# Mamba stage: state rows four apart, low part of du on GpSimd, double taps, one image in an odd and one in an even tile

## What was changed

The state rows `da` of the four images lie 4 elements apart and start 2 in, where they lay 1 apart; `xrstd`, `u` and `drelu` start 2 elements in. The low part of du moves from VectorE at step 5 to GpSimd at step 6. `xn` has a row block of its own for each image: one half of the partitions holds the image, the other half the same image one position later, so that one TensorE product takes two taps, and two products do what four did. ScalarE writes both halves, one image at step 12 of an odd tile ("shift0"), the other at step 9 of an even tile ("shift1"), where it wrote both images together at step 12 of an odd tile.

```diff
--- before.py
+++ after.py
@@ -36,20 +36,20 @@
 STEPS = H - 1
 
 
-PE_AT = {0: ["tap0", "tap1", "last3"], 1: ["tap2"], 2: ["tap3"], 3: ["z", "step0"], 4: ["project"],
+PE_AT = {0: ["tap0", "last3"], 1: ["tap2"], 3: ["z", "step0"], 4: ["project"],
          6: ["dt", "bc0"], 7: ["step1"], 8: ["sum0"], 10: ["conv0", "conv1", "conv2", "lnc"],
          11: ["conv3", "conv4", "over", "sum1"], 12: ["bc1"], 13: ["lnv"], 15: ["conv5", "sum2"]}
-ACT_AT = {5: ["high", "silu", "u", "z", "exp", "evacuate"], 6: ["relu"], 8: ["dt"], 9: ["bc0"],
-          10: ["line0", "dt2"], 11: ["lnc"], 12: ["shift"], 14: ["bc1", "lnv"], 15: ["line1", "convolved"]}
-DVE_AT = {2: ["gate"], 5: ["low"], 6: ["row0"], 9: ["row1"], 14: ["log"],
+ACT_AT = {5: ["high", "silu", "u", "z", "exp", "evacuate"], 6: ["relu"], 8: ["dt"], 9: ["bc0", "shift1"],
+          10: ["line0", "dt2"], 11: ["lnc"], 12: ["shift0"], 14: ["bc1", "lnv"], 15: ["line1", "convolved"]}
+DVE_AT = {2: ["gate"], 6: ["row0"], 9: ["row1"], 14: ["log"],
           15: ["ln_sum"]}
-POOL_AT = {0: ["delta_u"], 3: ["times_rstd"], 14: ["delta"]}
+POOL_AT = {0: ["delta_u"], 3: ["times_rstd"], 6: ["low"], 14: ["delta"]}
 SP_AT = {1: ["copy"], 8: ["copy_u"], 5: ["ln_load"], 14: ["weights"]}
 
 
 ACT_FIRST = {0: ["shift_first"], 1: ["dt_first"], 2: ["log_first"], 9: ["high"]}
-DVE_FIRST = {5: ["log_first"], 10: ["low"]}
-POOL_FIRST = {4: ["delta_first"], 5: ["delta_u"]}
+DVE_FIRST = {5: ["log_first"]}
+POOL_FIRST = {4: ["delta_first"], 5: ["delta_u"], 10: ["low"]}
 PE_FIRST = {4: ["over_first"]}
 SP_FIRST = {5: ["ln_load"], 9: ["copy", "copy_u"]}
 
@@ -65,6 +65,9 @@
 LEAD = {"du": 3, "decay": 2, "drive": 1, "load": 6, "pool_load": 9, "pool_drive": 3}
 
 POOLED = (3, 7, 11, 15)
+
+
+SKEW, STRIDE = 2, 4
 
 TASKS = [{"tap0": "u"}.get(n, n) for j in range(16) for n in PE_AT.get(j, ())
          if n[:2] in ("bc", "ln", "z", "dt") or n in ("tap0", "over")]
@@ -124,7 +127,7 @@
 
         bn = sb(ctx, "bn", [P, 24])
         wc = sb(ctx, "wc", [P, ncc])
-        wtap = sb(ctx, "wtap", [P, 2, 4, P])
+        wtap = sb(ctx, "wtap", [P, 2, 2, P])
         wdt = sb(ctx, "wdt", [P, P])
         nega = sb(ctx, "nega", [P, UN])
         lw = sb(ctx, "lw", [P, 6, P])
@@ -162,12 +165,12 @@
             xcen = sb(m, "xcen", [P, 2, T])
             xsq = sb(m, "xsq", [P, 2, T])
             xvar = sb(m, "xvar", [P, T])
-            xrstd = sb(m, "xrstd", [P, 2, T])
-            xn = sb(m, "xn", [P, PAIRS, 3 + 2 * T])
-            u = sb(m, "u", [P, 4, T])
+            xrstd = sb(m, "xrstd", [P, 2, 2 * SKEW + T])[:, :, SKEW:SKEW + T]
+            xn = sb(m, "xn", [P, N, 3 + 2 * T])
+            u = sb(m, "u", [P, 4, 2 * SKEW + T])[:, :, SKEW:SKEW + T]
             sz = sb(m, "sz", [P, 4, T])
             dabs = sb(m, "dabs", [P, T])
-            drelu = sb(m, "drelu", [P, T])
+            drelu = sb(m, "drelu", [P, 2 * SKEW + T])[:, SKEW:SKEW + T]
             dexp = sb(m, "dexp", [P, T])
             dln = sb(m, "dln", [P, T])
             dw = sb(m, "dw", [P, T])
@@ -176,7 +179,7 @@
             parts = sb(m, "parts", [P, 2, 2, T], F32R)
             seld = sb(m, "seld", [P, UN, P], F32R)
             bsp = sb(m, "bsp", [P, 2, 2, T])
-            da = sb(m, "da", [P, UN, T + N])
+            da = sb(m, "da", [P, UN, T + SKEW + STRIDE * (N - 1) + 2])
             dsp = sb(m, "dsp", [P, 2, T])
             yg = sb(m, "yg", [P, T])
             xpad3 = sb(m, "xpad3", [P, N, H + 2, HALF + 1])
@@ -444,10 +447,14 @@
         def span(buf, a, n, back):
             return buf[:, a + n - 1:a - 1 if a else None:-1] if back else buf[:, a:a + n]
 
+        def left(i):
+
+            return SKEW + STRIDE * (N - 1 - i)
+
         def elements(j, n, tile):
 
             i, kt = place(tile)
-            lo = N - 1 - i + (kt + 1) % 2
+            lo = left(i) + (kt + 1) % 2
             return da[:, j:j + n, lo:lo + T]
 
         def drives(bank, lo=1, hi=T + 1):
@@ -472,10 +479,10 @@
             i, kt = place(tile)
             if k == 0:
                 wait_bank(pe, ("u", tile))
-                pe.wait_ge(S["xn_ready"], tile // 2 + 1)
-            mm = pe.matmul(tmp_bank(("u", tile)), wtap[:, i % 2, k, :], span(xn[:, i // 2], kt % 2 * T + k, T, kt % 2),
-                           start=(k == 0), stop=(k == 3))
-            if k == 3:
+                pe.wait_ge(S["xn_ready"], tile + 1)
+            mm = pe.matmul(tmp_bank(("u", tile)), wtap[:, i % 2, k // 2, :], span(xn[:, i], kt % 2 * T + k, T, kt % 2),
+                           start=(k == 0), stop=(k == 2))
+            if k == 2:
                 mm.then_inc(S["tmp_done"], 1)
 
         def pe_task(pe, name, n):
@@ -483,7 +490,8 @@
             out_ = tmp_bank((name, n))
             if name == "z":
                 i, kt = place(n)
-                mm = pe.matmul(out_, wcs("gate_in", i % 2, P), span(xn[:, i // 2], kt % 2 * T + 3, T, kt % 2),
+                own = slice(C * (i % 2), C * (i % 2) + C)
+                mm = pe.matmul(out_, wcs("gate_in", i % 2, P)[own], span(xn[own, i], kt % 2 * T + 3, T, kt % 2),
                                start=True, stop=True)
             elif name == "dt":
                 pe.wait_ge(S["u_ready"], n + 1)
@@ -527,7 +535,7 @@
                 a.copy(bsp[:, n % 2, int(name[2:]), :], src).then_inc(S["bc_ready"], 1)
             elif name == "lnc":
 
-                since(a, "xn_ready", n - 1)
+                since(a, "xn_ready", 2 * (n - 1))
                 a.activation(xsq[:, n % 2, :], src, ACT.Square).then_inc(S["squared"], 1)
                 a.copy(xcen[:, n % 2, :], src).then_inc(S["centred"], 1)
             else:
@@ -559,7 +567,7 @@
             g.wait_ge(S["rstd"], n + 1)
             g.tensor_tensor(xcen[:, n % 2, :], xcen[:, n % 2, :], xrstd[:, n % 2, :], ALU.mult).then_inc(S["scaled"], 1)
 
-        def ln_shift(a, n):
+        def ln_shift(a, n, which=(0, 1)):
 
 
             a.wait_ge(S["scaled"], n + 1)
@@ -571,11 +579,16 @@
                 before = max(m for m in range(n) if norm_place(m) == (p, kt - 2))
                 a.wait_ge(S["out_mm"], 2 * before + 2)
             k = kt % 2 * T + 3
-            if kt % 2:
-
-                a.activation(xn[:, p, 0:3], xcen[:, n % 2, T - 3:T], ACT.Identity, bias=vec_c(1), scale=vec_c(0))
-            a.activation(xn[:, p, k:k + T], xcen[:, n % 2, :], ACT.Identity, bias=vec_c(1), scale=vec_c(0))\
-                .then_inc(S["xn_ready"], 1)
+            for half in (place(2 * n + e)[0] % 2 for e in which):
+                own = slice(C * half, C * half + C)
+                for rows, on in ((own, 0), (slice(C - C * half, P - C * half), 1)):
+                    if kt % 2:
+
+                        a.activation(xn[rows, 2 * p + half, 0:3 - on], xcen[own, n % 2, T - 3 + on:T], ACT.Identity,
+                                     bias=vec_c(1)[own], scale=vec_c(0)[own])
+                    done = a.activation(xn[rows, 2 * p + half, k - on:k - on + T], xcen[own, n % 2, :], ACT.Identity,
+                                        bias=vec_c(1)[own], scale=vec_c(0)[own])
+                done.then_inc(S["xn_ready"], 1)
 
         def log_one_plus(a, n):
             a.wait_ge(S["d_exp"], n + 1)
@@ -623,9 +636,9 @@
             since(a, "du_spread", driven(n - 1, -1))
             a.copy(parts[:, n % 2, 0, :], dlt[:, 1, :]).then_inc(S["high"], 1)
 
-        def low_part(v, n):
-            v.wait_ge(S["high"], n + 1)
-            v.tensor_tensor(parts[:, n % 2, 1, :], dlt[:, 1, :], parts[:, n % 2, 0, :].bitcast(F32), ALU.subtract).then_inc(S["split"], 1)
+        def low_part(e, n):
+            e.wait_ge(S["high"], n + 1)
+            e.tensor_tensor(parts[:, n % 2, 1, :], dlt[:, 1, :], parts[:, n % 2, 0, :].bitcast(F32), ALU.subtract).then_inc(S["split"], 1)
 
         def copy_delta(sp, n):
 
@@ -712,7 +725,7 @@
             else:
                 v.wait_ge(S["dbu_done"], driven(n, j))
             i, kt = place(n)
-            bank, lo = j % 4, N - 1 - i
+            bank, lo = j % 4, left(i)
             h = da[:, j, lo:lo + T + 1]
             if kt == 0:
                 start, a, d = 0.0, h[:, 1:], drives(bank)
@@ -757,14 +770,15 @@
         def project_out(pe, n):
 
             i, kt = place(n)
-            p, k = i // 2, 3 + kt % 2 * T
+            k = 3 + kt % 2 * T
+            own = slice(C * (i % 2), C * (i % 2) + C)
             pe.wait_ge(S["y_gated"], n + 1)
             since(pe, "out_evac", n * 2)
             for odd, lo in ((1, 0), (0, C)):
                 o = ps[lo:lo + C, O_BANK, 0:T // 2]
                 y = yg[:, T - 1 - odd:None if odd else 0:-2] if kt % 2 else yg[:, odd:T:2]
                 pe.matmul(o, wcs("proj_out", 0, C), y, start=True, stop=False)
-                mm = pe.matmul(o, wcs("residual", i % 2, C), xn[:, p, k + odd:k + T:2], start=False, stop=True)
+                mm = pe.matmul(o, wcs("residual", i % 2, C)[own], xn[own, i, k + odd:k + T:2], start=False, stop=True)
             mm.then_inc(S["out_mm"], 1)
 
 
@@ -1126,7 +1140,7 @@
```

(38 more changed lines are left out.)

## What the kernel has to compute

```python
xn = (xf - mu) / jnp.sqrt(var + EPS) * ln_g + ln_b
chunks = xn.reshape(B, L, 4, C // 4).transpose(2, 0, 1, 3).reshape(4 * B, L, C // 4)
...
xz = jnp.einsum('gld,ed->gle', x, in_proj_w)
xi, z = jnp.split(xz, 2, axis=-1)
xc = conv1d(xi, conv_w)                  # D_CONV = 4 taps, causal, per channel
u = jax.nn.silu(xc + conv_b)
dt, Bm, Cm = jnp.split(jnp.einsum('gld,ed->gle', u, x_proj_w), ...)
delta = jax.nn.softplus(dt @ dt_proj_w.T + dt_proj_b)
h = h * exp(delta * A) + (delta * u) * Bm    # scan over L = 56 * 56, 16 states
y = (h * Cm).sum(states) + u * D
y = y * jax.nn.silu(z)
out = chunks + jnp.einsum('gld,ed->gle', y, out_proj_w)
```

## Where the time went without the edit

| | us |
|---|---|
| Time, median of 3 (range) | 1540.71 (1538.82 to 1542.34) |
| The profiled execution's own time, and its span | 1540.31, 1538.3 |
| Window 640 to 1300 us, inside the Mamba stage: TensorE busy | 636.25 |
| VectorE busy | 651.00 |
| GpSimd busy | 594.17 |
| ScalarE busy | 525.70 |
| GpSimd product with C (L736), usual durations | 1.77 in one half of the tiles, 2.10 in the other |

### One profiled run, no edit

One profiled execution on the slowest core, in us unless ns is written; L12 is line 12 of the kernel. 1 busy time (PEld: TensorE's weight loads), 2 busy tenths in 40 slices (PEclk: granted clock), 3 DMA queues, 4 the chain that ended last, 5 costly groups with the idle time before them and its releaser, 6 DMA issues.

```text
span 1538.3 us, 35060 instructions; the slowest of 8 cores (1531.9 to 1538.3 us)
## 1 busy us (share of the span) xinstructions
PE 1492.2 (97%) x13990; PEld 1176.0 (76%) x13990; DVE 1192.5 (78%) x1911; ACT 766.0 (50%) x1344; POOL 635.1 (41%) x411
## 2 busy tenths in 40 slices
PE   8999999999999998889899999999999998999999
PEld 8999999999999995344455555555555554899999
DVE  6777777776555556899999999999999999433444
ACT  0000000244343324787878787888878785354322
POOL 0000000000000000889888899889899888300000
PEclk9999999999999999999999999999999999999999
DMA  6845545245322311898879887898888887000001
GB/s 195 267 174 197 194 175 198 81 116 158 104 84 88 102 45 52 192 241 216 208 180 218 221 210 201 214 224 208 209 204 220 205 230 211 3 4 5 5 33 60
DMA packets 123347, 236.59 MB, mean 154 GB/s; under 512 B 26544, under 2 KB 109872, under 8 KB 123184
## 3 DMA queue, kind: packets, MB, share of 16 engines
q1 hardware_dynamic: 118288, 207.73, 50.5%
q10 hardware_dynamic: 4896, 26.62, 4.3%
HBM read 190.95 MB, written 43.35 MB: 152 GB/s over the span
## 4 chain that ended last, share of the span: by engine, by line
PE 49%; PEld 18%; DVE 15%; issue 12%; ACT 3%; DMA 1%; POOL 1%; DVEq 0%; PEldq 0%; SPq 0%; ACTq 0%; POOLq 0%
PE ps L282 18%; PEld ps L282 18%; PE ps L951 14%; DVE ps L699 7%; DVE da L727 5%; PE ps L799 3%; PE ps L747 3%; PE ps L476 2%; PE ps L676 2%; PE ps L677 2%; PE ps L498 1%; ACT da L689 1%; DVE parts L628 1%; DMA dsp<-delta_copy 1%; DVE da L725 1%
## 5 line engine op out<-in xcount | busy, mean ns | idle before, releaser
L282 PE MATMUL ps<-xparts,signs 128*128 128x392 f32 x3072 | 568.4, 347 | 5.5 <-DVE xparts L306 3.3
L282 PEld LDWEIGHTS ps<-xparts,signs 128*128 128x128 f32 x3072 | 566.5, 189 | 7.5 <-DVE xparts L306 4.0
L736 POOL TENSOR_TENSOR room<-da,bsp 128x896 f32<-128x896 f32 x224 | 442.1, 1977 | 67.7 <-DVE da L725 48.4
L727 DVE TENSOR_TENSOR_SCAN da<-da,ps 128x449 f32<-128x449 f32 (+1 forms) x336 | 355.5, 1072 | 3.2 <-ACT da L689 3.2
L1404 POOL MEMSET seld<- 128x2048 f32 x1 | 1.8, 1812 | 586.5 <-DVEq L193 586.5
L326 DVE BATCH_NORM_STATS2 stats<-ps 128x6 f32<-128x392 f32 x256 | 144.8, 567 | 103.2 <-PE ps L282 103.2
L689 ACT ACTIVATE da<-da,nega 128x448 f32<-128x448 f32 x336 | 211.9, 661 | 13.4 <-DMA da<-delta_copy 12.7
L699 DVE TENSOR_TENSOR ps<-ps,bsp 128x448 f32<-128x448 f32 x336 | 204.3, 608 | 11.8 <-PE ps L677 11.8
L676 PE MATMUL ps<-parts,seld 128*128 128x448 f32 x336 | 183.7, 547 | 18.5 <-DVE da L727 16.9
L971 DVE SCALAR_TENSOR_TENSOR pv<-ps,R 128x56 f32<-128x56 f32 (+1 forms) x394 | 95.3, 242 | 131.2 <-PE ps L951 127.9
L951 PE MATMUL ps<-pv,early 128*64 128x56 f32 x6600 | 193.3, 220 | 0.6 <-ACT pv L1001 0.6
(11 more groups left out here) (142 smaller groups left out, 1579.2 us busy)
## 6 DMA issues: line engine op xcount, KB each, us to landing
da<-delta_copy SPq DMA_DIRECT2D x336, 224.0 KB, 5.9
xpad<-in_x_pairs SPq DMA_DIRECT2D x31, 841.0 KB, 4.5
da<-delta_u_copy SPq DMA_DIRECT2D x112, 224.0 KB, 5.7
dsp<-delta_copy SPq DMA_DIRECT2D x112, 224.0 KB, 5.7
y_pairs<-yout ACTq DMA_DIRECT2D x30, 784.0 KB, 4.3
yin<-y_pairs SPq DMA_DIRECT2D x30, 784.0 KB, 4.4
delta_copy<-dlt SPq DMA_DIRECT2D x28, 224.0 KB, 2.4
delta_u_copy<-dlt SPq DMA_DIRECT2D x28, 224.0 KB, 7.2
```

The costliest lines, as they stand in the source:

```text
L282: mm = pe.matmul(ps[:, b * QT + q, 0:QN], signs[:, layer, kx * 2 + ab, :], xparts[:, b, part, q * QR + ab:q * QR + ab + QR, kx:kx + W], st ...
L727: v.tensor_tensor_scan(a, a, d, start, ALU.mult, ALU.add).then_inc(S["scan_done"], 1)
L736: g.tensor_tensor(prod[:, j % 8:j % 8 + 2, :], elements(j, 2, n), bsp[:, n % 2, 1:2, :].to_broadcast([P, 2, T]), ALU.mult).then_inc(S["pro ...
```

## A guess before measuring

VectorE was taken as the Mamba stage's limit, ScalarE in 12 even tiles. 16 tiles 0.9 us shorter (-14 us), the 12 about 0.9 us longer (+11 us) and 0.7 us off the start gave 1537 us, range 1522 to 1551.

## On the chip

Run time went up by 1.1%.

The changed kernel takes 1556.32 us (median of 5, lowest 1556.04), against 1540.71 us: ratio 1.011, 95% interval 1.0097 to 1.0123. It is 15.6 us slower, where 1537 us was forecast, and lies above the forecast range. The profiled execution has a span of 1554.5 us.

A forecast was written before the change was run, and what follows sets the result against it.

The forecast's parts named there:

- The term of the waits for TensorE: In the Mamba stage, fewer taps remove some of the waits for TensorE, about 0.3 us a tile.
- The burst: ScalarE's new writes in even tiles, directly ahead of the decays of steps 12 to 14: 1.6 us in the mean.
- the short writes: Two short writes on ScalarE on top of the two new ones, in half of the even tiles: about 0.55 us.
- the 0.6 us of waits for TensorE: In even tiles, waits for TensorE hidden behind ScalarE's new writes, taken off the tile's growth: 0.6 us.
- the forecast of -3.7 us: Whole kernel: -14 us from 16 tiles, +11 us from 12 even tiles, about 0.7 us off the start.

## Looking back

### Why the prediction was wrong

The main cause of the slowdown is the place of the second image's write on ScalarE, step 9 of each even tile, between the decays of steps 11 and 12. With that write alone moved to step 3, where ScalarE had been idle for 3.56 us, the kernel took 1532.08 us instead of 1556.32: 24.2 us less, more than the whole loss of 15.6 us. The prediction saw this cause. It went wrong in how much was left to gain elsewhere, and it missed a second cause on TensorE.

1. *VectorE is the limit, and without new work on ScalarE a tile gets about 0.9 us shorter: 0.65 us by the low part, 0.3 us by waits for TensorE that fewer taps remove.* Half right. In the first odd tiles the length fell from 24.91 to 24.14 us, 0.77 less. In the odd tiles from 7 on, where the products of the row recurrence are added to TensorE, it rose from 24.94 to 25.11. The term of the waits for TensorE is the step that failed: in these tiles they did not vanish but grew from 0.24 to 0.72 us a tile (core 3). The forecast counted the two taps that TensorE loses, and not that z and the residual now take 64 rows where they took 128. In the changed kernel each change between the two stopped the weight loads for 0.35 us, and the output projection went from 0.97 to 2.11 us, right ahead of the spread of du that VectorE needs next. With these products put back to 128 rows the kernel took 1546.51 us, 9.8 us less than 1556.32, the waits for TensorE in these tiles were gone, and the tiles took 24.27 us. The Trainium skill, "TensorEngine Tiling (Array Packing)", section "Key Properties", states that changing the tiling mode drains the engine. The pauses of this trace agree with it, 0.35 us for each change here. The odd tiles were not free of new work on ScalarE either: their write takes 2.10 us where it took 0.93 (1.43 for 0.65 without the short ones), but no wait of VectorE stands behind it. On the forecast of 0.9 us less in nine tiles this is the largest error: measured 0.17 us more, 9 x 1.07 = 9.6 us.

2. *In 12 even tiles ScalarE is the limit already, and they grow by about 0.9 us.* Right in kind, a little low: they grew by 1.21 us (24.83 to 26.04), so 3.7 us more in all. The burst was put at 1.6 us in the mean and came to 1.84 (1.55 without the short writes, 2.12 with them, as from 1150.60 to 1152.72 us), since a write cost 0.77 us and not 0.65. Taking off the 0.6 us of waits for TensorE, the forecast's own terms gave 1.0 us, not 0.9, and with 1.84 they give 1.24, close to the 1.21 measured. These waits, though, were only 0.27 us in a mean even tile of the kernel before; where the rest of the 0.6 us came from is open. That the burst lies on the path is shown by the waits of VectorE for decays, 1.20, 0.68 and 0.33 us in one tile, which went from 15.2 to 2.3 us in 400 us of the stage when the write was moved.

3. *The low part taken off VectorE gives about 0.65 us a tile outside the even tiles.* Right in kind. With it put back on VectorE the kernel was 6.0 us slower still (1562.36), the first odd tiles by 0.83 us each, the odd ones from 7 on by 0.18, hidden by the wait for TensorE, and the even ones not at all, where VectorE waits for ScalarE; some 2.5 us of the 6.0 lie ahead of the first gate product. GpSimd had the room: its product with C went from a mean of 1.98 to 1.79 us with the new offsets.

4. *The start gains about 0.7 us.* Wrong by 4 to 5 us: the first gate product came 3 to 4 us later. The forecast counted the two taps fewer and not the writes. Two waits grew. TensorE waits 5.33 us for the second image of the first pair, which the changed kernel writes after the softplus of tile 0, and with it VectorE's wait for the first spread of du went from 2 to 3 us up to 4.8 to 6.2. VectorE's wait for the log sum of tile 1 then went from 0.76 to 5.38 us, behind ScalarE's 3.09 us of writes in the first tile and two TensorE products that took 1.70 us for 0.92 at a granted clock of 0.58. That the writes are the cause is read from the order in the trace; no run took them away, and the start stayed late in all four experiments (median first gate at 652.3 to 655.3 us, before 649.7). How the loss divides between the two waits and the lower clock is open.

Added up against the forecast of -3.7 us: 9.6 (odd tiles from 7 on), 3.7 (even tiles) and 4 to 5 us (start) make 17 to 18 of the 19.3 us that were missed. The rest is in the other tiles and behind the last gate product, where the mean of the eight cores grew from 216.8 to 219.5 us, and was not followed up. The mean span of the cores grew by 17.8 us in the two profiled executions and the time by 15.6, so the sum holds to within some 2 us.

With both causes taken away, the write at step 3 and 128 rows, the kernel took 1524.18 us, 0.9907 of the time before. So the taps, the offsets and the low part together are worth 16.5 us (14 by the ratio), the late start included, and the change lost 32.1 us by the place of one write and by 64 rows in the products of z and the residual. What the taps and the offsets are worth alone was not tried.

### What to carry to other kernels

When an instruction is added to an engine that works in written order, find the stretch in which it runs without a gap up to something that the limiting engine needs, and put the new work outside it. Here the same write cost 1.88 us a tile at step 9 and nothing that shows at step 3 (24.16 us, the first odd tiles 24.14), though ScalarE was busy for only 85% of the stage (557.55 of 660 us). A matrix product over half the rows is not a cheaper one when it stands between products over all rows: with zero weights on the unused half it took 1.15 us less for a projection of four products.

### What the runs showed of the hardware that was not expected

- A change between products of 128 and 64 rows made TensorE's weight loads pause for 0.35 us each (median of 77 changes in either direction between 640 and 1300 us on core 3, the shortest 0.29), at a granted clock of 1.0 in that stage. Between products of the same rows the median is 0.
- GpSimd's product over 128x896 floats took 2.10 us in half of the tiles before and 1.77 us in the others. The long ones are those where the state's offset in its row was 0, 1 or 4 elements, the short ones those with 2 or 3; with offsets of 2 or 3 modulo four in all tiles the mean is 1.79 us. The products over 448 went from 1.11 to 0.98 us. This was read from the two traces; the offsets alone were not tried.
- ScalarE's write of 448 elements took 0.75 us on 64 partitions as on 128.
- The same VectorE subtraction took 0.60 us in one tile and 1.33 us in the next, in the kernel with the low part put back.
